# Output projection of the local attention in plain fp32, with a new order on every engine

### Which function is being tuned?

```python
h = shift_token(x)
q, k, v = split(h @ wqkv)                 # 128 -> 3 x 512
q, k = rotary_xpos(l2norm(q) * qs, l2norm(k) * ksc)
o = local_attention(q, k, v)
x = x + o @ wo                            # 512 -> 128: the changed product
h = layernorm(shift_token(x)) * lg + lb
a, g = split(h @ w1 + b1)
x = x + (a * gelu(g)) @ w2 + b2           # hidden width 341
```

### Which lines change?

The attention's output is written out of PSUM once, as fp32 (OT), and the weight stays fp32 (WO, loaded straight into its place). The output projection is 4 plain fp32 products per chunk in place of 12 rounded ones. The rounding of the weight on ScalarE, its low part on GpSimd, and the low part of the output on VectorE are gone. Beside that, the order of calls on every engine and of the DMA issues, and the table of PSUM banks, are written anew; the calls themselves are otherwise the same. The core of the diff, with one stretch of the order on TensorE:

```diff
 USERS = [
-    [("Q1", 1), ("TK0", 1), ("S1", 1), ("V0", 2), ("TQ0", 2), ("WO", 1), ("S2", 2), ("Q0", 4), ("TQ1", 3),
...
+    [("K0", 1), ("TQ1", 0), ("S2", 0), ("S0", 1), ("O1", 1), ("WO", 1), ("G1", 0), ("TK0", 3), ("V1", 3), ("P1", 3),
...
-    OTH = sb("OTH", [NPAIR, CH], F32R)
-    OTL = sb("OTL", [NPAIR, CH], F32R)
+    OT = sb("OT", [NPAIR, CH])
...
-    WOH = sb("WOH", [DEPTH, NPAIR, 128], F32R)
-    WOL = sb("WOL", [DEPTH, NPAIR, 128], F32R)
+    WO = sb("WO", [DEPTH, NPAIR, 128])
...
         def load_wo():
-            sp.dma_start(raw_wo, a["wo"]).then_inc(wo_in, 16)
+            sp.dma_start(WO[:].rearrange("p l n m -> p (l n m)"), a["wo"]).then_inc(wo_in, 16)
...
         def wo(t):
             u, l, at = t // MP, layer(t) % DEPTH, t % MP * CH
-            on.wait_ge(wo_lo, 1)
+            on.wait_ge(wo_in, 16)
             on.wait_ge(o_copied, TPC * (t + 1))
             if t % MP == 0:
                 vacant(on, "WO", u)
             to = PS[:, BANK["WO", u], at:at + CH]
             for p in range(NPAIR):
-                pe.matmul(to, WOH[:, l, p, :], OTH[:, p, :], start=(p == 0), stop=False)
-                pe.matmul(to, WOL[:, l, p, :], OTH[:, p, :], start=False, stop=False)
-                ins = pe.matmul(to, WOH[:, l, p, :], OTL[:, p, :], start=False, stop=(p == NPAIR - 1))
+                ins = pe.matmul(to, WO[:, l, p, :], OT[:, p, :], start=(p == 0), stop=(p == NPAIR - 1))
             ins.then_inc(wo_mm, 1)
...
-        def rest_of_o(t, i):
-            on.wait_ge(o_hi, TPC * t + i + 1)
-            dve.tensor_tensor(OTL[:, :, 128 * i:128 * i + 128],
-                              PS[:, BANK[f"O{i}", t], :].rearrange("p (n k) -> p n k", n=NPAIR),
-                              OTH[:, :, 128 * i:128 * i + 128].bitcast(F32), ALU.subtract).then_inc(o_copied, 1)
...
-        def high_wo():
-            on.wait_ge(wo_in, 16)
-            act.copy(WOH[:].rearrange("p l n m -> p (l n m)"), raw_wo).then_inc(wo_hi, 1)
...
-        def split_o(t, i):
+        def copy_o(t, i):
             on.wait_ge(wo_mm, t)
             on.wait_ge(valued, TPC * t + i + 1)
-            act.copy(OTH[:, :, 128 * i:128 * i + 128],
-                     PS[:, BANK[f"O{i}", t], :].rearrange("p (n k) -> p n k", n=NPAIR)).then_inc(o_hi, 1)
+            act.copy(OT[:, :, 128 * i:128 * i + 128],
+                     PS[:, BANK[f"O{i}", t], :].rearrange("p (n k) -> p n k", n=NPAIR)).then_inc(o_copied, 1)
...
-        def low_wo():
-            on.wait_ge(wo_hi, 1)
-            pool.tensor_tensor(WOL[:].rearrange("p l n m -> p (l n m)"), raw_wo,
-                               WOH[:].rearrange("p l n m -> p (l n m)").bitcast(F32), ALU.subtract).then_inc(wo_lo, 1)
...
+        values(14, 0)
+        turn_back(13)
+        values(14, 1)
+        turn_p(15, 0)
         to_gate(13, 0)
-        turn_p(14, 3)
         to_gate(13, 1)
+        turn_p(15, 1)
+        wo(14)
+        turn_p(15, 2)
         to_gate(13, 2)
-        values(14, 0)
+        values(15, 0)
+        turn_rows(14)
+        turn_p(15, 3)
         to_up(13, 0)
-        values(14, 1)
         to_up(13, 1)
         to_up(13, 2)
-        scores(15, 1)
         down(13)
-        wo(14)
-        turn_p(15, 0)
-        turn_p(15, 1)
-        turn_rows(14)
-        turn_p(15, 2)
+        values(15, 1)
         turn_y(13)
```

More of the change, by code:

```diff
@@ L235, in build_program @@
     at, stages = 0, []
-    for width in (DEPTH * 3 * INNER, DEPTH * 2 * HID, DEPTH * INNER, 4 * NTILE * DH, C_END - C_CAU, 256, 256):
+    for width in (DEPTH * 3 * INNER, DEPTH * 2 * HID, 4 * NTILE * DH, C_END - C_CAU, 256, 256):
         stages.append(staged[:, at:at + width])
@@ L703, in _ @@
         keep_warm("K0", 0, 5)
+        turn_ln(1)
+        keep_warm("Q0", 0, 2)
         project(0, 0, K)
-        turn_ln(1)
+        project(0, 0, Q)
         project(0, 1, K)
-        keep_warm("Q0", 0, 2)
-        project(0, 0, Q)
         project(0, 1, Q)
+        fold_b1(0)
         project(1, 0, Q)
+        project(1, 0, K)
+        project(0, 0, V)
+        keep_warm("LT", 2, 1)
+        project(0, 1, V)
+        keep_warm("TK0", 0, 1)
         a_turn_w()
+        turn_ln(2)
         project(1, 1, Q)
-        project(0, 0, V)
-        project(1, 0, K)
-        project(0, 1, V)
+        turn(0, 0, K)
         a_merge()
+        turn(0, 0, Q)
         project(1, 1, K)
-        keep_warm("TK0", 0, 1)
-        turn(0, 0, K)
-        fold_b1(0)
-        project(1, 0, V)
-        turn(0, 0, Q)
-        keep_warm("LT", 2, 1)
-        turn_ln(2)
+        turn(0, 1, K)
         scores(0, 0)
         turn(0, 1, Q)
-        turn(0, 1, K)
+        fold_b1(1)
+        project(1, 0, V)
+        scores(0, 1)
+        turn_p(0, 0)
         project(2, 0, Q)
-        fold_b1(1)
-        turn_ln(3)
-        turn(1, 0, Q)
-        scores(0, 1)
-        turn(1, 0, K)
-        turn_p(0, 0)
-        project(2, 0, K)
-        scores(1, 0)
-        turn_p(0, 1)
-        turn(1, 1, Q)
-        project(2, 1, Q)
-        turn_p(0, 2)
-        turn(1, 1, K)
-        values(0, 0)
-        project(2, 1, K)
+        turn(1, 0, Q)
+        turn(1, 0, K)
+        project(2, 0, K)
+        turn_p(0, 1)
+        scores(1, 0)
+        values(0, 0)
+        project(2, 1, Q)
+        turn(1, 1, K)
+        project(2, 1, K)
+        turn_p(0, 2)
+        turn(1, 1, Q)
+        keep_warm("O1", 1, 1)
+        turn_ln(3)
         turn_p(0, 3)
@@ L746, in _ @@
         project(1, 1, V)
+        values(0, 1)
         project(2, 0, V)
-        values(0, 1)
         turn_p(1, 0)
+        wo(0)
+        turn_p(1, 1)
         project(2, 1, V)
+        turn_p(1, 2)
         project(3, 0, Q)
-        turn_p(1, 1)
-        wo(0)
+        turn_rows(0)
+        project(3, 0, K)
+        turn_p(1, 3)
         values(1, 0)
-        turn_rows(0)
-        turn_p(1, 2)
-        project(3, 0, K)
+        values(1, 1)
+        project(3, 1, Q)
         turn(2, 0, Q)
-        turn_p(1, 3)
+        project(3, 1, K)
         turn(2, 0, K)
-        project(3, 1, Q)
-        keep_warm("O1", 1, 1)
-        values(1, 1)
+        turn_back(0)
+        wo(1)
+        turn(2, 1, Q)
         project(3, 0, V)
-        turn_back(0)
-        project(3, 1, K)
-        turn(2, 1, K)
-        wo(1)
         to_gate(0, 0)
         to_gate(0, 1)
-        turn(2, 1, Q)
+        turn(2, 1, K)
         scores(2, 0)
@@ L784, in _ @@
         turn_p(2, 1)
+        project(4, 0, K)
         project(3, 1, V)
         turn_p(2, 2)
+        turn_back(1)
         project(4, 0, Q)
-        turn_back(1)
-        turn_p(2, 3)
-        project(4, 0, K)
         values(2, 0)
-        turn(3, 1, K)
-        project(4, 0, V)
-        turn(3, 1, Q)
         project(4, 1, Q)
         project(4, 1, K)
+        turn_p(2, 3)
+        turn(3, 1, K)
+        to_gate(1, 0)
+        turn(3, 1, Q)
         values(2, 1)
-        project(4, 1, V)
-        to_gate(1, 0)
         scores(3, 1)
+        turn_p(3, 0)
         to_gate(1, 1)
-        turn_p(3, 0)
         to_gate(1, 2)
         to_up(1, 0)
+        wo(2)
         to_up(1, 1)
         turn_p(3, 1)
+        project(4, 0, V)
         to_up(1, 2)
-        wo(2)
-        values(3, 0)
         turn_rows(2)
+        turn(4, 0, K)
         turn(4, 0, Q)
-        turn(4, 0, K)
         turn(4, 1, Q)
         down(1)
+        scores(4, 0)
+        values(3, 0)
         turn(4, 1, K)
-        scores(4, 0)
+        turn_p(3, 2)
+        project(4, 1, V)
         turn_back(2)
+        turn_p(3, 3)
+        project(5, 0, Q)
         scores(4, 1)
-        project(5, 0, Q)
+        values(3, 1)
+        project(5, 0, K)
+        wo(3)
         to_gate(2, 0)
-        project(5, 0, K)
+        project(5, 0, V)
+        project(5, 1, K)
+        turn_rows(3)
+        project(5, 1, Q)
+        turn_p(4, 0)
         to_gate(2, 1)
         to_gate(2, 2)
-        turn_p(3, 2)
         to_up(2, 0)
@@ L862, in _ @@
         turn(6, 0, Q)
         turn(6, 0, K)
-        turn_rows(4)
-        down(3)
+        project(6, 1, V)
+        scores(6, 0)
         turn_p(5, 0)
         turn(6, 1, K)
+        project(7, 0, Q)
+        turn_rows(4)
+        project(7, 0, K)
+        turn_p(5, 1)
         turn(6, 1, Q)
-        turn_p(5, 1)
-        scores(6, 0)
+        project(7, 1, K)
+        scores(6, 1)
+        values(5, 0)
         turn_p(5, 2)
-        project(7, 0, K)
-        project(7, 0, Q)
-        scores(6, 1)
@@ L875, in _ @@
         turn_p(5, 3)
[L876 removed]
+        project(7, 1, Q)
+        project(7, 0, V)
+        values(5, 1)
+        turn_p(6, 0)
         turn_back(4)
[L878 to L882 removed]
         turn_p(6, 1)
         wo(5)
+        to_gate(4, 0)
         to_gate(4, 1)
[L886 removed]
+        turn_p(6, 2)
         to_gate(4, 2)
+        turn_rows(5)
+        project(7, 1, V)
         to_up(4, 0)
[L889 removed]
@@ L932, in _ @@
         values(7, 1)
+        a_project(1, Q)
         to_gate(6, 0)
         a_values(1)
+        wo(7)
         to_gate(6, 1)
-        a_project(1, Q)
```

(729 more changed lines are left out.)

1063 lines of the change are left out of this document (457 added, 606 removed), and 110 rows, old and new, of the table USERS.

### Where does the old version spend its time?

How to read it: one execution, slowest core, us unless ns; L and a number is a source line. 1 busy time by engine, 2 the same in 40 slices (tenths; PEclk the granted TensorE clock), 3 DMA queues, 4 the chain that set the end, 5 groups by cost and what they waited for, 6 DMA issues and landing times. The chain is left out here.

```text
span 431.7 us, 10894 instructions; the slowest of 8 cores (427.2 to 431.7 us)
## 1 busy us (share of the span) xinstructions
PE 364.2 (84%) x3883; PEld 297.5 (69%) x3883; DVE 351.8 (82%) x900; ACT 328.0 (76%) x977; POOL 260.2 (60%) x269
## 2 busy tenths in 40 slices
PE   7565888979889987999999688987889879968875
PEld 3344666758768776888877577876778768857664
DVE  4999988976969987878999977989698868992753
ACT  3536796689898869879776677847899899879941
POOL 3675796758747776455237592755868574964400
PEclk9978798969999989999999899989899999989997
DMA  7552002200202100120000201011020110120000
GB/s 191 184 122 63 2 2 49 52 1 2 62 2 48 28 0 2 27 50 3 2 0 2 63 4 24 2 25 27 2 50 16 34 42 2 44 55 14 14 2 24
DMA packets 9046, 14.45 MB, mean 33 GB/s; under 512 B 1312, under 2 KB 4000, under 8 KB 8992
## 3 DMA queue, kind: packets, MB, share of 16 engines
q1 hardware_dynamic: 8992, 13.75, 13.2%
HBM read 5.36 MB, written 0.52 MB: 14 GB/s over the span
## 5 line engine op out<-in xcount | busy, mean ns | idle before, releaser
L2895 POOL TENSOR_TENSOR T<-T,SIN 128x512 f32<-128x512 f32 x64 | 82.0, 1287 | 41.4 <-DVE SIN L1306 28.0
L2316 ACT ACTIVATE P<-PS,MX 128x128 f32<-128x128 f32 x256 | 92.1, 399 | 9.0 <-DVE MX L1343 8.7
L2912 POOL TENSOR_TENSOR P<-P,RI 128x512 f32<-128x512 f32 x64 | 66.2, 1040 | 49.4 <-DVE RI L1349 49.1
L2902 POOL TENSOR_TENSOR T<-T,RN 128x512 f32<-128x512 f32 x64 | 66.1, 1051 | 21.1 <-DVE RN L1337 20.5
L2316 ACT ACTIVATION_READ_ACCUMULATOR P<-PS,MX 128x1 f32 x256 | 60.3, 237 | 0.0
L464 PE MATMUL PS<-WH,YH 128*128 128x512 f32 x96 | 45.0, 469 | 9.1 <-DVE G L1409 2.1
L518 PE MATMUL PS<-IDENT,P 128*128 128x128 f32 x256 | 38.9, 279 | 11.2 <-POOL P L2912 6.1
L1288 DVE TENSOR_REDUCE SS<-SQ 128x8 f32<-128x512 f32 x64 | 42.2, 676 | 7.5 <-ACT SQ L2284 7.3
L2284 ACT ACTIVATE SQ<-PS 128x512 f32<-128x512 f32 x64 | 38.8, 624 | 10.3 <-PE PS L466 5.4
L1296 DVE TENSOR_TENSOR T<-PS,TAB 128x512 f32<-128x512 f32 x64 | 43.3, 680 | 3.5 <-ACT SQ L2284 2.2
L1306 DVE TENSOR_TENSOR SIN<-PS,TAB 128x512 f32<-128x512 f32 x64 | 43.5, 681 | 3.1 <-ACT SQ L2284 1.7
(11 more groups left out here) (143 smaller groups left out, 940.5 us busy)
## 6 DMA issues: line engine op xcount, KB each, us to landing
VP<-VP SPq DMA_DIRECT2D x60, 128.0 KB, 2.3
ROWS<-in_table_dram SPq DMA_DIRECT2D x2, 512.0 KB, 8.6
ROWS<-in_L_ffn_wqkv_dram SPq DMA_DIRECT2D x3, 256.0 KB, 7.2
ROWS<-in_L_ffn_wqkv_dram SPq DMA_DIRECT2D x1, 768.0 KB, 5.8
ROWS<-in_w_dram SPq DMA_DIRECT2D x1, 682.0 KB, 10.6
X<-in_L_attn_x_dram SPq DMA_DIRECT2D x4, 128.0 KB, 3.6
ROWS<-in_wo_dram SPq DMA_DIRECT2D x1, 512.0 KB, 10.9
out_dram<-X SPq DMA_DIRECT2D x4, 128.0 KB, 1.8
```

Source lines behind the costliest of these rows:

```text
L2316: ins = act.activation(P[:, g, p, :], PS[:, b, 128 * p:128 * p + 128], ACT.Exp, bias=MX[:, g, p:p + 1], accum_out=SM[:, g, p:p + 1])
L2895: pool.tensor_tensor(T1[:, k, :], T1[:, k, :], SIN[:, x, :], ALU.add).then_inc(added[x], 1)
L2902: pool.tensor_tensor(heads, heads, RN[:, t % 2, i, HEADS * x:HEADS * x + HEADS].unsqueeze(2).broadcast_to([128, HEADS, DH]), ALU.mult).the ...
L2912: pool.tensor_tensor(P[:, g], P[:, g], RI[:, g, :].unsqueeze(2).broadcast_to([128, NPAIR, 128]), ALU.mult).then_inc(p_scaled, 1)
```

### How long did it take before?

| what | value |
|---|---|
| time, median of runs | 432.83 us (431.22 to 447.37) |
| span of the profiled execution, slowest core | 431.7 us |
| spans of all cores | 427.2 to 431.7 us |
| granted TensorE clock, mean of the core | 0.946 of full |
| TensorE busy | 364.2 us, 84%, 3883 products |
| VectorE busy | 351.8 us, 82%, 900 instructions |
| ScalarE busy | 328.0 us, 76%, 977 instructions |
| GpSimd busy | 260.2 us, 60%, 269 instructions |

### What happened to the run time?

Faster: a run takes 2.3% less time than it did.

The changed kernel takes 422.44 us (421.64 to 422.84) against 432.44 us in the same runs: a ratio of 0.9774, with a 95% interval of 0.9756 to 0.9792. That is 9.8 us (0.0226 x 432.4) off, where 12 were forecast. Times given here are medians of all executions of a kernel; the ratios, and the gains worked out from them, leave out executions that ran over 1% longer on one die or on both, with granted clocks down to 0.79.

What follows compares the result with a forecast made beforehand. The prediction took a chain of waits passing between engines, not one engine, to bound the kernel. A gain of 16 us less 4 us made 12 us off 432 us, predicting 421 us, range 410 to 431 us.

Steps and rivals of the forecast that it cites:

- No single engine sets the end, so a saving counts by its part on the chain.: Where the change acts, TensorE is busy 84% and VectorE 82%; the chain of waits passes from engine to engine.
- The subtraction is worth 16 us, its share of the last part of the chain extended to the whole span.: VectorE's removed low-half subtraction, 21.6 us in all: 5.8 us on the followed chain, extended to 16 us of 432 us.
- 3.8%: The VectorE subtraction's share of the last 152 us of the followed chain of waits, 5.8 us.
- The plain products add 5.5 us to TensorE, of which 3 to 4 lie on the chain.: Output projection on TensorE: eight fp32 pieces 1.7 us against twelve rounded products 1.4, 5.5 us more over 16 chunks.
- the prediction's strongest case for the other side: TensorE carries all 5.5 us more, the new order lengthens its waits, freed VectorE time only becomes idle: 438 us.
- The splitting of the weight in the opening has little on the path.: Removing the weight's split, about 3 us on two engines in the opening, was to bring little on the path.
- The order may go 8 us either way.: The newly laid order could fill freed VectorE time or open new waits; unpriced by the profile, given 8 us either way.

### Why was the prediction right, and which of its terms were not?

The main cause is VectorE's time. Holding the attention's output as a high and a low part cost VectorE 32 subtractions of 681 ns, 21.6 us; with them alone taken out of the old program (low part left out) the kernel took 425.98 us against 432.27, 5.6 us less by the ratio, and with 32 idle reductions of the same length, which nothing reads, put on VectorE in the changed program it took 431.61 against 422.44, 8.1 us more by the ratios. With the arithmetic alone changed and the order of calls left as before, the kernel took 424.52 us; with the new order and the arithmetic left as before, 432.59 us. So the arithmetic makes 8.4 of the 9.8 us, and the order alone makes none.

Point by point:

- *No single engine sets the end, so a saving counts by its part on the chain.* Right in that a us of work on VectorE or ScalarE was worth only a part of a us; the share of the chain was not that part (next point). 21.6 us of pieces on VectorE were worth 5.6 us (old order) to 8.1 us (new order), and 21.0 us of idle copies on ScalarE cost 3.8 us. After the change of arithmetic alone, VectorE was busy 20.2 us less and idle 10.5 us more.
- *The subtraction is worth 16 us, its share of the last part of the chain extended to the whole span.* The step that failed most: mis-sized by a factor of two to three, with 5.6 to 8.1 measured. Two things failed in it, as the stretches of the run with the arithmetic alone changed show, which also drops the weight's split and takes the plain products (medians over the eight cores of the profiled executions). In the part in which the chain had been followed, the share was too high: from the ninth projection on, 171 us, that run is 3.9 us shorter, where 3.8% says 6.5. And the share does not extend: in the 257 us before, it is 4.6 us shorter, where 3.8% says 9.8, and 4.0 of these lie in the opening, up to the first projection (65.9 to 61.9 us). A piece's share of the chain says how much it stands in the way now. When it goes, other waits grow (VectorE before ScalarE's squares, 7.3 to 11.7 us, and before the residual addition that takes the projection, 7.1 to 10.3 us) and take back a part.
- *The plain products add 5.5 us to TensorE, of which 3 to 4 lie on the chain.* The size was near: 1.92 against 1.66 us a projection, 4 us in all. The part on the path was too high: with twelve rounded products, and still no subtraction, in the new order the kernel took 422.27 against 422.44 us, so the price by the ratios is 0.7 us, give or take 2.0. TensorE was the busiest engine by records (84%), and the prediction's strongest case for the other side rested on that. The Trainium skill, page "Perfetto Trace Analysis", section "Identifying the Most-Contended Engine", warns that on TensorE the busy share of products is no good measure of how close a kernel is to the engine's limit, while on VectorE it is a fair one. The runs do not test this: at VectorE's 0.4 us for each us, 4 us would have cost 1.6, which lies within 0.7 give or take 2.0.
- *The splitting of the weight in the opening has little on the path.* It was worth somewhat more than nothing. With the calls in the order of before, the first projection started at 63.1 us without the subtraction and at 61.8 us with the weight's split gone as well (both on core 0): 1.3 us. The times of the two whole runs do not separate it.
- *The order may go 8 us either way.* It went almost nowhere: with the new arithmetic the ratio went from 0.9805 in the old order to 0.9774 in the new, 1.3 us, where the two intervals still overlap, and with the old arithmetic the new order took 432.59 against 432.27 us.

That the total came so near, 9.8 us for 12, is in part luck: two terms erred in opposite directions, a gain of 16 us that was 6 to 8, and a cost of 4 us that was 0.7, give or take 2.0. What stays open is how the remaining 2 to 4 us divide among the weight's split, the shorter way from copy to product, and the order.

### What carries over to other kernels?

Where several engines are each about 80% busy and hand work to one another, as in this kernel, price work taken off one of them at a fraction of the summed length of its pieces, here 0.3 to 0.4 for VectorE and 0.2 for ScalarE, and not at its share of the chain, which ignores the next wait in line. The fraction can be measured: add idle work of the same size to that engine, read by nothing, and see what it costs. Here this was done in the changed kernel; in the kernel before, ahead of any rewriting, it was not tried. A high/low split of an operand is worth looking at as a whole: twelve rounded products took only 0.26 us less of TensorE per projection than four plain ones in fp32, and the two subtractions that they need took 1.36 us of VectorE per projection.
